# Last layer of a four-layer graph network: convolution of chunks 1 to 5 on VectorE, eight buffer pairs, GpSimd over both channel halves at once

## What was changed

The four-tap convolution of chunks 1 to 5 moves: TensorE makes one projection per half, and VectorE applies the taps from PSUM, with the last three columns kept in `past` for the next chunk. Chunks 0, 6 and 7 keep the convolution by matmul. ScalarE's copy of the first half falls away in chunks 1 to 5. GpSimd's products and ScalarE's copy of the last state take both halves in one instruction. There are eight pairs of buffers in place of six from chunk 2 on.

```diff
-            z2_pairs = [[cut(CH) for _ in range(NH)] for _ in range(4)]
-            w_pairs = z2_pairs + [region(1)[2:4], region(1)[6:8]]
+            wide = [cut(NH * CH) for _ in range(4)]
+            wide += [arena[:, N + i * CH:N + (i + NH) * CH] for i in (2, 6, 0, 4)]
+            wide = [w.rearrange("p (h t) -> p h t", h=NH) for w in wide]
+            w_pairs = [[w[:, h, :] for h in range(NH)] for w in wide]
...
-                return t % 4 if t < S else (t - S) % len(w_pairs)
+                if t < S:
+                    return t % 4
+                return (t - S) % 6 if t < 2 * S else t % 8
...
+            def conv_on_pe(k):
+                return k == 0 or k > 5
...
                 elif step in ("x0", "x1"):
                     i = int(step[1])
-                    pe.wait_ge(m["xz_sb"], 3 * k + 2 + i)
+                    if conv_on_pe(k) or i == 0:
+                        pe.wait_ge(m["xz_sb"], xz_before(k) + 2 + i)
+                    else:
+                        pe.wait_ge(m["conv_rdy"], NH * (k - 1) + 1)
+                        pe.wait_ge(m["past_rdy"], NH * k + 1)
+                    if not conv_on_pe(k):
+                        nc.tensor.matmul(PB[:, :], win[:, i * P:(i + 1) * P], hT, start=True, stop=True)\
+                            .then_inc(m["xz_ps"], 1)
+                        return
                     for j in range(K):
                         last = nc.tensor.matmul(PB[:, :], wink[:, j, i * P:(i + 1) * P], h_all[:, j:j + CH],
                                                 start=(j == 0), stop=(j == K - 1))
...
-                for h in range(NH):
-                    if before is not None:
-                        pool.wait_ge(m["summed"], summed(before) + h + 1)
-                    nc.gpsimd.tensor_tensor(w_pairs[pair(t)][h], own(c)["dtu"][h], bs[t % BUFS], ALU.mult)\
-                        .then_inc(m["dBu_rdy"], 1)
+                if before is not None:
+                    pool.wait_ge(m["summed"], summed(before) + NH)
+                nc.gpsimd.tensor_tensor(wide[pair(t)], own(c)["dtu2"], both(bs[t % BUFS]), ALU.mult)\
+                    .then_inc(m["dBu_rdy"], NH)
                 if t >= 2 and is_pool(t - 2):
                     s = t - 2
                     pool.wait_ge(c_in[s % BUFS], 16 * (s // BUFS + 1))
-                    for h in range(NH):
-                        pool.wait_ge(m["kept"], NH * s + h + 1)
-                        w = w_pairs[pair(s)][h]
-                        nc.gpsimd.tensor_tensor(w, w, cs_[s % BUFS], ALU.mult).then_inc(m["prod_p"], 1)
+                    pool.wait_ge(m["kept"], NH * s + NH)
+                    w = wide[pair(s)]
+                    nc.gpsimd.tensor_tensor(w, w, both(cs_[s % BUFS]), ALU.mult).then_inc(m["prod_p"], NH)
...
+                elif step in ("conv0", "conv1"):
+                    if conv_on_pe(k):
+                        return
+                    h = int(step[4])
+                    cv = o["u"][h]
+                    dve.wait_ge(m["xz_ps"], 4 * k + 3 + h)
...
+                    seq(nc.vector.tensor_scalar(cv, PB[:, :], cw[:, h, K - 1:K], cb[:, h:h + 1], ALU.mult, ALU.add))
+                    for j in range(1, K):
+                        tap = cw[:, h, K - 1 - j:K - j]
+                        seq(nc.vector.scalar_tensor_tensor(out=cv[:, 0:j], in0=past[:, h, K - 1 - j:K - 1], scalar=tap,
+                                                           in1=cv[:, 0:j], op0=ALU.mult, op1=ALU.add))
+                        if j == K - 1:
+                            nc.vector.tensor_copy(past[:, h, :], PB[:, CH - K + 1:CH]).then_inc(m["past_rdy"], 1)
+                        ins = nc.vector.scalar_tensor_tensor(out=cv[:, j:], in0=PB[:, 0:CH - j], scalar=tap,
+                                                             in1=cv[:, j:], op0=ALU.mult, op1=ALU.add)
+                        if j < K - 1:
+                            seq(ins)
+                    ins.then_inc(m["conv_rdy"], 1)
...
-        DVE_STEPS = [("stats", -2), ("a", SP_P), ("bc", SP_LN)]
+        DVE_STEPS = [("stats", -2), ("conv0", 4), ("conv1", 6), ("a", SP_P), ("bc", SP_LN)]
```

More of the change, by code:

```diff
@@ L113, in build @@
         lnc = sb("lnc", [P, 2, 4])
+        past = sb("past", [P, NH, K - 1])
         mst = sb("mst", [P, 4, 4])
@@ L1001, in build @@
                  "prod_v prod_p summed yz_rdy o_ps o_read ovar orstd o_rdy o_out osb_free A_rdy "
-                 "cw_in wk_rdy stage_rdy bc_out sp_p sp_a zs_rdy hpow opow lnc_rdy").split()
+                 "cw_in wk_rdy stage_rdy bc_out sp_p sp_a zs_rdy hpow opow lnc_rdy past_ps past_rdy").split()
         m = {n: sem("m_" + n) for n in names}
@@ L1294, in fast_mamba @@
             wink = cut(K * DI).rearrange("p (k d) -> p k d", k=K)
-            z2_pairs = [[cut(CH) for _ in range(NH)] for _ in range(4)]
-            cwb = [z2_pairs[0][0], z2_pairs[0][1]]
-            cw_all = z2f[:, at[0] - 8 * CH:at[0] - 6 * CH].rearrange("p (d k) -> p d k", k=K)
-            w_pairs = z2_pairs + [region(1)[2:4], region(1)[6:8]]
+            wide = [cut(NH * CH) for _ in range(4)]
+            cw_all = wide[0].rearrange("p (d k) -> p d k", k=K)
+            wide += [arena[:, N + i * CH:N + (i + NH) * CH] for i in (2, 6, 0, 4)]
+            wide = [w.rearrange("p (h t) -> p h t", h=NH) for w in wide]
+            w_pairs = [[w[:, h, :] for h in range(NH)] for w in wide]
             osb = qf[:, 0:CH]
@@ L1307, in own @@
                 v = region(k + 1 if k + 1 < NC else 2)
-                return dict(u=v[0:2], dt=v[2:4], zs=v[4:6], dtu=v[6:8], nr=[v[6], nr1], stage=v[7])
+                at0 = (k + 1 if k + 1 < NC else 2) * N + 6 * CH
+                pairs = [arena[:, at0 - i * CH:at0 - (i - NH) * CH].rearrange("p (h t) -> p h t", h=NH) for i in (0, 4, 6)]
+                return dict(dtu2=pairs[0], dt2=pairs[1], u2=pairs[2], u=v[0:2], dt=v[2:4], zs=v[4:6], dtu=v[6:8], nr=[v[6], nr1], stage=v[7])
             def is_pool(t):
@@ L1353, in sp_bank, with xz_before @@
                 return decay((k - 1) * S + n + 1, h)
+            def conv_on_pe(k):
+                return k == 0 or k > 5
+            def xz_before(k):
+                return sum(3 if conv_on_pe(j) else 2 for j in range(k))
             def steps(table, t):
@@ L1389, in pe_prep @@
                     else:
-                        pe.wait_ge(m["xz_sb"], 3 * k + 1)
+                        pe.wait_ge(m["xz_sb"], xz_before(k) + 1)
                     nc.tensor.matmul(PB[:, :], win[:, DI + i * P:DI + (i + 1) * P], hT, start=True, stop=True)\
@@ L1476, in act_prep @@
                 elif step == "silu":
[L1477 to L1480, removed]
+                    if conv_on_pe(k):
+                        act.wait_ge(m["xz_sb"], xz_before(k) + 3)
+                        nc.scalar.activation(o["u"][0], o["u"][0], ACT.Silu).then_inc(m["u_rdy"], 1)
+                        act.wait_ge(m["xz_ps"], 4 * k + 4)
+                        nc.scalar.activation(o["u"][1], PB[:, :], ACT.Silu, bias=cb[:, 1:2]).then_inc(m["u_rdy"], 1)
+                    else:
+                        act.wait_ge(m["xz_sb"], xz_before(k) + 2)
+                        for h in range(NH):
+                            act.wait_ge(m["conv_rdy"], NH * (k - 1) + h + 1)
+                            act.wait_ge(m["past_rdy"], NH * k + h + 1)
+                            nc.scalar.activation(o["u"][h], o["u"][h], ACT.Silu).then_inc(m["u_rdy"], 1)
                     nc.scalar.copy(h_all[:, 0:K - 1], h_all[:, CH:CH + K - 1]).then_inc(m["carried"], 1)
@@ L1502, in act_prep @@
                             free(act, (k - 1) * S + SP_P + 1, h)
+                        else:
+                            act.wait_ge(m["past_rdy"], NH)
                         nc.scalar.activation(sp_bank(k, SP_P, h)[:, :], ev[h], ACT.Identity, bias=1.0)\
@@ L1515, in act_keep @@
                 if is_pool(t):
[L1516 to L1521, removed]
+                    if h == 0:
+                        act.wait_ge(m["scanned"], NH * t + NH)
+                        nc.scalar.copy(state[:, :, t % S], wide[pair(t)][:, :, CH - 1]).then_inc(m["kept"], NH)
+                    return
+                act.wait_ge(m["prod_v"], done_v(t) - NH + h + 1)
+                nc.scalar.copy(state[:, h, t % S:t % S + 1], decay(t, h)[:, CH - 1:CH]).then_inc(m["kept"], 1)
             def free(act, t, h):
@@ L1560, in pool_dtu, with both @@
                 o = own(k)
-                for h in range(NH):
[L1562 to L1565, removed]
+                pool.wait_ge(m["dt_rdy"], NH * k + NH)
+                pool.wait_ge(m["bc_out"], 16 * (k + 1))
+                nc.gpsimd.tensor_tensor(o["dtu2"], o["dt2"], o["u2"], ALU.mult).then_inc(m["dtu_rdy"], NH)
+            def both(row):
+                return row.unsqueeze(1).broadcast_to([P, NH, CH])
             def pool_main(pool, t):
@@ L1574, in pool_main @@
                 before = pair_before(t)
-                if before is None and pair(t) >= 4:
```

(34 more changed lines are left out.)

## The computation

```python
def _mamba(h, w_in, conv_w, conv_b, w_xp, w_dt, b_dt, A_log, D_skip, w_out):
    L = h.shape[0]
    xz = h @ w_in
    xc, z = (xz[:, :D_INNER], xz[:, D_INNER:])
    xpad = jnp.pad(xc, ((D_CONV - 1, 0), (0, 0)))
    xconv = sum((xpad[k:k + L] * conv_w[:, k] for k in range(D_CONV))) + conv_b
    u = jax.nn.silu(xconv)
    dbc = u @ w_xp
    dt = jax.nn.softplus(dbc[:, :DT_RANK] @ w_dt + b_dt)
    B = dbc[:, DT_RANK:DT_RANK + D_STATE]
    C = dbc[:, DT_RANK + D_STATE:]
    A = -jnp.exp(A_log)
    dA = jnp.exp(dt[:, :, None] * A[None])
    dBu = dt[:, :, None] * B[:, None, :] * u[:, :, None]

    def step(hst, inp):
        dAt, dBut, Ct = inp
        hst = dAt * hst + dBut
        return (hst, hst @ Ct)
    _, ys = lax.scan(step, jnp.zeros((D_INNER, D_STATE), h.dtype), (dA, dBu, C))
    y = ys + u * D_skip
    y = y * jax.nn.silu(z)
    return y @ w_out
h = jax.nn.relu(adj @ x @ gcn_w + gcn_b)   # then a layernorm, then _mamba(h, ...)
```

## Baseline

| | |
|---|---|
| median of 3 runs | 1282.32 us (1279.9 to 1286.98) |
| profiled execution, its span | 1284.67 us, 1282.9 us |
| last layer's turns | from about 700 us to the end |
| busy of 250 us, from 800 to 1050 us | TensorE 233.9, VectorE 195.0, GpSimd 221.8, ScalarE 149.5 |
| busy of 150 us, from 1050 to 1200 us | TensorE 119.9, VectorE 134.6, GpSimd 144.2, ScalarE 100.6 |
| GpSimd idle ahead of L1581 (all of it), until L1427 | 17.8 us |
| GpSimd idle ahead of L1589 (all of it), until L1521 | 19.7 us |

### One profiled run, no edit

The page is one execution under the profiler, slowest core; times in us unless marked ns, Lnnn a source line. Parts: engine busy times, 40 slices in busy tenths (PEclk is TensorE's granted clock), DMA queues, the critical chain, the costliest instruction groups (busy, mean ns, idle before and its releaser), DMA issues.

```text
span 1282.9 us, 16979 instructions
## 1 busy us (share of the span) xinstructions
PE 1069.8 (83%) x5955; PEld 593.9 (46%) x5955; DVE 896.9 (70%) x1771; ACT 560.1 (44%) x1068; POOL 552.3 (43%) x517
## 2 busy tenths in 40 slices
PE   5567666699999499999898998989899897969674
PEld 3466666466666255555343433434344343323231
DVE  4888888553434568787702688597886969898984
ACT  5788888410000210000015474565665656767541
POOL 0000000200000000101001799989797988999993
PEclk9755665599999799999999899999899998888887
DMA  9789989000000000000001243334343333343431
GB/s 306 275 292 321 321 313 334 29 1 1 1 1 1 2 1 1 1 1 1 17 1 43 91 138 110 132 108 139 100 131 103 127 128 122 135 132 133 148 130 37
DMA packets 64396, 141.37 MB, mean 110 GB/s; under 512 B 8744, under 2 KB 13616, under 8 KB 64304
## 3 DMA queue, kind: packets, MB, share of 16 engines
q1 hardware_dynamic: 64304, 140.22, 32.3%
HBM read 137.57 MB, written 2.62 MB: 109 GB/s over the span
## 4 chain that ended last, share of the span: by engine, by line
PE 22%; issue 9%; DVE 9%; POOL 8%; ACT 2%; DVEq 0%; POOLq 0%; ACTq 0%
PE bank L1427 9%; PE bank L589 6%; POOL z L1581 3%; PE bank L1397 3%; DVE bank L1628 2%; POOL z L1589 2%; POOL big L1581 1%; DVE z L1635 1%; DVE bn L1594 1%; POOL big L1589 1%; PE bank L1412 1%; DVE bank L1642 1%; PE bank L1391 1%; PE bank L1403 1%; DVE big L1635 1%
## 5 line engine op out<-in xcount | busy, mean ns | idle before, releaser
L1581 POOL TENSOR_TENSOR z<-big 128x512 f32<-128x512 f32 x184 | 228.7, 1269 | 17.1 <-PE bank L1427 16.6
L1427 PE MATMUL bank<-z,ident 128*128 128x512 f32 x368 | 194.3, 663 | 44.8 <-DVE z L1635 39.2
L589 PE MATMUL bank<-big,z 128*128 128x512 fp8e4 x768 | 184.1, 387 | 6.6 <-PEq L597 3.9
L611 PE MATMUL bank<-z,big 128*128 128x387 bf16 x1024 | 171.7, 330 | 17.0 <-DVE z L663 17.0
L1539 ACT ACTIVATE bank<-big,alog 128x512 f32<-128x512 f32 x256 | 166.3, 684 | 37.6 <-DVE big L1617 24.1
L484 PE MATMUL bank<-z,big 128*128 128x384 bf16 x1024 | 173.6, 328 | 3.3 <-DVE z L538 3.3
L348 PE MATMUL bank<-ident_bf,q_mem 128*128 128x128 bf16 x1024 | 118.5, 288 | 65.4 <-DVE q_mem L398 65.3
L367 ACT CAST big<-bank 128x1024 fp8e4<-128x1024 bf16 x128 | 126.6, 1023 | 50.2 <-PE bank L348 50.0
L1628 DVE TENSOR_TENSOR_SCAN bank<-bank,state,z 128x512 f32<-128x512 f32 x94 | 116.4, 1279 | 38.7 <-ACT bank L1539 16.7
L611 PEld LDWEIGHTS bank<-z,big 128*128 128x128 fp8e4 x1024 | 99.8, 98 | 88.8 <-DVE z L663 17.4
L1427 PEld LDWEIGHTS bank<-z,ident 128*128 128x128 f32 x368 | 74.8, 210 | 137.7 <-DVE z L1635 64.7
(11 more groups left out here) (176 smaller groups left out, 1333.8 us busy)
## 6 DMA issues: line engine op xcount, KB each, us to landing
z<-in_adj_dram SPq DMA_DIRECT2D x128, 512.0 KB, 5.9
big<-bc_rows SPq DMA_DIRECT2D x256, 256.0 KB, 3.5
out_dram<-q_mem SPq DMA_DIRECT2D x8, 256.0 KB, 2.4
z<-in_L_gnn_conv_w_dram SPq DMA_DIRECT2D x1, 512.0 KB, 3.6
bc_rows<-big SPq DMA_DIRECT2D x8, 64.0 KB, 2.4
win<-in_L_gnn_w_in_dram SPq DMA_DIRECT2D x1, 256.0 KB
wout<-in_L_gnn_w_out_dram SPq DMA_DIRECT2D x1, 128.0 KB
w0T<-in_L_gnn_W_dram SPq DMA_DIRECT2D x1, 64.0 KB, 1.8
```

The source lines that it names most:

```text
L589: last = nc.tensor.matmul(l3_bank(k)[:, :], z1[:, jb, part * D:(part + 1) * D], at8[:, 4 * k:4 * k + 4, jb, :], start=(i == 0), stop=(i == ...
L611: last = nc.tensor.matmul(bank[r % 8][:, 0:ZW - 1], at8[:, r, jb, :], z2[:, jb, 0:ZW - 1], start=(jb == 0), stop=(jb == T - 1))
L1427: nc.tensor.matmul(Y[h][:, :], ident[:, :], w_pairs[pair(t)][h], start=first_of_chunk(t), stop=last_of_chunk(t)).then_inc(m["summed"], 1)
L1581: nc.gpsimd.tensor_tensor(w_pairs[pair(t)][h], own(c)["dtu"][h], bs[t % BUFS], ALU.mult)\
```

## Forecast, written ahead of the run

The last layer's turns bound the end: GpSimd in late chunks, TensorE and GpSimd in early ones, where VectorE becomes tightest. Gains of 18 us (chunks 0 to 4) and 7.5 (5 to 7) sum to 25: 1258 us, range 1238 to 1281.

## Measured

Change in run time: +3.8%.

The changed kernel takes 1330.8 us (median of 4 runs, 1328.9 to 1337.2) against 1284.3 us for the kernel before (1279.9 to 1287.0). The ratio is 1.0375, with a 95% interval of 1.0352 to 1.0399: slower, where faster was forecast. The profiled execution's span is 1327.9 us.

A forecast was written before the change was run, and what follows sets the result against it.

The forecast's parts named there:

- the forecast gains: Last layer: 18 us together in chunks 0 to 4, 7.5 in chunks 5 to 7, 25 us in sum.
- Price of a half of the convolution on VectorE: Four passes of 0.68 to 0.75 us and four small instructions, serial: an estimated 3.8 us, 7.6 per chunk.
- VectorE becomes the tightest engine of chunks 0 to 4: In chunks 0 to 4 VectorE's busy time goes from about 57 us to 64 to 65, making it tightest.
- Early chunks of about 69 us with the convolution on VectorE: Chunks 0 to 4 take about 69 us with some waiting: gains 4 us in chunk 0, 3.5 in each other.
- TensorE's relief: Chunks 0 to 4: two convolutions of 3.43 us each give way to two single projections, 5.1 us less per chunk.
- Joined GpSimd instructions save 3.5 us per chunk: Every chunk: joining 25 pairs, with near 0.15 us of fixed cost per instruction, saves about 3.5 us on GpSimd.
- GpSimd's 96%: Late chunks: GpSimd is busy 96% of the time and sets the pace.
- Eight pairs end most of GpSimd's 17.8 us of waiting for sums: Eight pairs of buffers should end most of the 17.8 us for which GpSimd waits for sums.
- The strongest way to the other side: VectorE's 7.6 us add almost whole to chunks 0 to 4, TensorE gives nothing back: near 1303 us; chance of slower 0.10.
- 78% of 72 us: VectorE's busy share of an early chunk before the change, taken as about 57 us.
- the 7.5 of the late chunks: Chunks 5 to 7 gain about 2.5 us each by GpSimd alone, 7.5 together.

## Looking back

### Why the prediction was wrong

The main cause of the slowdown: thirty VectorE instructions on 1 to 3 columns, which add the kept columns at a chunk's edge and have two operands in SBUF, stood while GpSimd was at work. They took 41.8 us where 6.6 would have done, on an engine that the convolution had just made the tightest. With their first operand read from PSUM instead, and nothing else changed, the kernel took 1282.6 us, 48 us less than the changed kernel and 0.2% less than the kernel before (interval 0.1% to 0.3%). That kernel computes the first three columns of chunks 1 to 5 from other columns, so it shows where the time goes and is no repair. It also shows a second miss: without any standing the time is still 1282.6 us and not the 1258 that were forecast, as most of the forecast gains did not come.

- Price of a half of the convolution on VectorE, put at 3.8 us: this is the step that failed, and it turned the sign. The four long passes were sized well, 3.0 us together (787, 750, 748 and 738 ns). The small instructions were counted at about 0.2 us from their width, and took 1.39 us on average; a half came to 7.4 us, and a chunk of two to 14.7 instead of 7.6. A clue lay in the operands: VectorE's scans and products of the kernel before take one tensor operand from PSUM, while GpSimd is busy nearly all the time. The change put the first ones with two SBUF operands between them (in the last layer).
- VectorE becomes the tightest engine of chunks 0 to 4: right, and two runs fit with this giving the standing its weight. Thirty such instructions, put into the changed kernel with its convolution back on TensorE, stood for some 26 us, and the time rose by only 4 us, from 1291.8 to 1295.6; VectorE had 14 us idle per chunk there. Twenty put behind the convolution on VectorE, into the kernel whose small instructions read PSUM, took 34.5 us, 30 of them standing, and the time rose by 36, from 1282.6 to 1318.6, though nothing waits for what they make.
- Early chunks of about 69 us with the convolution on VectorE: without the standing chunks 1 to 4 take 71.8 us on average, against 72.9 before; with it 81.9. TensorE's relief is real (62 to 64 us busy in chunks 1 to 3 instead of 67 to 69 with the convolution on TensorE), but what remains of VectorE's waiting, 5 to 9 us per chunk, takes most of the gain. So about 1 of the 3.5 us expected per chunk would have come even then, and in chunk 0, 1.9 us longer than before, none of the 4.
- Joined GpSimd instructions save 3.5 us per chunk: right in busy time (64.4 to 60.9 us in a late chunk), wrong in what it brings. The late chunks became 0.6 to 0.8 us shorter, not 2.5. What GpSimd saved became waiting: its waits for ScalarE's copy of the last state, which follows VectorE's scan, rose from 0.2 to 8.5 us in chunks 5 and 6. VectorE has 58.6 us of work in those 64.3, so GpSimd's 96% did not make it the only limit; that VectorE sets the pace there now is likely, but no run isolates it. (Chunk 6 of before is also 65.0 us, not 66.1: the last start of the row that I read was that of its second half.)
- Eight pairs end most of GpSimd's 17.8 us of waiting for sums: missed. 13.6 of them lie in chunk 0, where the change keeps four pairs; only 4.2 lie in chunks 1 to 4. In the changed kernel the wait in chunk 0 rose to 25.9 us.
- The strongest way to the other side, 1303 us because VectorE's idle time is latency that does not give way to the convolution: the right engine, but the wrong mechanism and too small.
- Sums: the rows of 1266 ns for 512 columns and 201 ns for 4 give 0.19 us of fixed cost by a straight line, 4.8 us per chunk, and not the 0.15 that was taken. That 3.5 came out is in part luck: two halves in a row took 2.46 us, less than twice 1.27, and one joined product takes 2.35. 78% of 72 us is 56, not 57. Chunk 0, put at 77 us before, would gain 8 at the 69 us forecast, not 4. Five times 7.6 us less the 7.5 of the late chunks on top of 1282 gives 1313 us, so 1303 has only about three quarters of it added.

Of the 48 us, 35 are the standing itself. Where the other 13 come from stays open. While a half stands, ScalarE's silu waits for it (24.4 us over chunks 1 to 4, against 6.8 without the standing) and so does TensorE's second projection (17.7 us, against 4.7). TensorE's mean granted clock in chunks 1 to 3 was lower too, 0.88 to 0.90 against 0.95 to 0.98, and the same matmuls kept it busy for 66 to 69 us in place of 62 to 64. Neither was isolated; the 36 us that came with 30 of standing behind the convolution show that part of such a surplus needs no wait for the result.

### What to carry to other kernels

Before work moves to VectorE beside a busy GpSimd, look where each tensor operand lies: with two in SBUF, instructions on 1 to 3 columns took 1.39 us here in place of 0.22, and the trace booked the wait as busy time. Find it by a group whose mean does not follow its width, and by ends that coincide with GpSimd's ends; with one operand in PSUM it was gone. And look at the second engine before you price a saving on the first: with GpSimd busy 96% and VectorE 90%, 3.5 us less of GpSimd's work made a late chunk 0.6 to 0.8 us shorter.

### What the runs showed of the hardware

- An instruction of VectorE on 1 to 3 columns with two SBUF operands took 0.22 us with GpSimd idle, and up to 2.40 us beside GpSimd instructions of 2.35 us; with one operand in PSUM it took 0.217 to 0.221 us in all thirty cases.
- It need not get in when the GpSimd instruction under way ends: with GpSimd's products cut into halves of about 1.25 us, issued without a gap, one took 12.56 us, through ten whole ones, until GpSimd had nothing to issue. The Trainium skill, "SBUF — State Buffer", section "SBUF: two separate sides", says that whichever starts first holds the pair for its whole instruction while the other blocks; the 27 stands beside instructions of 2.35 us, each of which ended with one, agree to within 0.05 us, and the long one goes beyond it.
- GpSimd showed no loss by this: its joined product takes 2.35 us with the small instructions standing beside it and without them.
